# A graph network's last gather pass is rewritten as a dense product with a transposed byte matrix

### Which function is being tuned?

```python
def L1(x, ...):                       # four times
    hw = h @ Ws[l]
    agg = zeros.at[dst].add(enorm * hw[src])
    agg = agg + self_norm * hw + bs[l]
    ...                               # norm over everything, relu
def L2(mu, x, ...):
    h_mu = relu(mu @ W3.T)
    cat_feat = concatenate([h_x[dst], h_e, h_mu[dst]], axis=1)
    agg = relu(segment_sum(cat_feat, src) @ W4.T)
    return relu(h_x + h_mu + agg)
def L3(...):
    h = concatenate([seg_sum, seg_max, seg_mean, u], axis=1)
    return relu(h @ W1 + b1) @ W2 + b2
```

### What does the change do?

The matrix is built a second time with rows and columns exchanged (`adjt`). It is cleared in the first pass beside `adj`; its cells are computed behind those of `adj`; it is scattered by GpSimd in four quarters, one in each inner layer behind the gathers of that layer's virtual rows. The gather pass in source order and the run ends behind it are replaced by a fifth dense product, with the small network and the final sums between its blocks. The gathers of the attribute pass's run ends move behind the last quarter, since the cells now lie in that buffer.

```diff
@@ clearing, ScalarE's queue
             def adj_zero(row):
-                act.dma_start(adj[bass.ds(row, P), :].rearrange("p (a e) -> p a e", a=2), zero_half).then_inc(sem("adj_zero"), 16)
+                for t in (adj, adjt):
+                    act.dma_start(t[bass.ds(row, P), :].rearrange("p (a e) -> p a e", a=2), zero_half).then_inc(sem("adj_zero"), 16)
@@ SyncE
-            gather_pass(same_src, order_idx, runs, N4, NIT)
...
+            sp.wait_ge(sem("adjt_full"), 16 * TILES)
+            sp.wait_ge(sem("terms"), UE + NG2)
+            sp.wait_ge(sem("table_out"), TP + 16)
+            for g in range(NG2):
+                with sp.Fori(0, NK) as r:
+                    for i in range(NR):
+                        adj_in(UE + g, g, r, i, adjt)
+                if g:
+                    out_rows(g - 1)
+            out_rows(NG2 - 1)
@@ GpSimd
-            adj_out(TILES // 4, TILES)
-
+            adj_out(adj_cells, CELL, "adj_full", TILES // 4, TILES)
             pool.wait_ge(sem("adj_full"), 16 * TILES)
+            for l in range(LAYERS):
+                for s in range(3):
+                    pool.wait_ge(sem(f"layer_table{s}"), (l + 1) * (16 * PER_SLOT[s]))
+                    pool.sem_inc(sem("turns"), 1)
+                virtual_rows(srow)
+                adj_out(adjt_cells, CELLT, "adjt_full", l * TILES // LAYERS, (l + 1) * TILES // LAYERS)
+
+            pool.wait_ge(sem("adjt_full"), 16 * TILES)
...
-            gather_pass("fwd", N4 - NCH, 16 * NIT, 32, TP + 16)
-            runs_done(3)
-            pool.wait_ge(*dve_at("he_ready"))
-            ends(AG, runs64, endrow[1], 2 * NG)
+            pool.wait_ge(sem("table_out"), TP + 16)
+            pool.wait_ge(sem("terms"), UE + NG2)
+            virtual_rows(drow)
@@ TensorE
-            gather_pass(N4, NIT, beside=mlp)
+            pe.wait_ge(sem("terms"), UE + NG2)
+            for g in range(NG2):
+                def beside(r):
+                    if r == 2 and g:
+                        turned(g - 1)
+                    for m in range(2):
+                        for i in range(3):
+                            if r == MLP_AT[m] + 2 * i:
+                                mlp(g * 2 + m, i)
+                dense(UE + g, g % 2, g == 0, LAYERS, beside)
+            turned(NG2 - 1)
@@ VectorE
+            cell_of(CELL, srow, own_s, own_d)
+            cell_of(CELLT, drow, own_d, own_s)
...
+            for g in range(NG2):
+                for r in range(NK):
+                    to_bf16(UE + g, r)
+                    if g and r < 5:
+                        finish(g - 1, r)
+                    if g == 0 and r == NK // 2:
+                        virtual_terms(LAYERS)
+                    for m in range(2):
+                        if 0 <= r - MLP_AT[m] + 3 < 3:
+                            gather3(g * 2 + m, r - MLP_AT[m] + 3)
+                        if r == MLP_AT[m] + 4:
+                            store3(g * 2 + m)
```

More of the change, by code:

```diff
@@ L188, in gnn_kernel @@
         CS = sb("CS", [1, P + 1])
-        srow = sb("srow", [P, NV], I32)
-        srow_f = sb("srow_f", [P, NV])
+        srow, drow = (sb(n, [P, NV], I32) for n in ("srow", "drow"))
+        row_f = sb("row_f", [P, NV])
         vrow = sb("vrow", [P, NV])
@@ L324, in gnn_kernel @@
         assert NP - n_nodes < QW - 512
-        adj_cells = adj.rearrange("r (c o) -> (r c) o", o=1)
+        ZEROS = 16 * 2 * AB
+        adj_cells, adjt_cells = (t.rearrange("r (c o) -> (r c) o", o=1) for t in (adj, adjt))
         table_n = table.rearrange("(j p) d -> p j d", p=P)
@@ L423, in chunk_idx @@
                 sp.dma_start(IDX[:, i, :], a["src_q"][:, bass.ds(c * 8, 8)]).then_inc(sem(f"idx_in{i}"), 16)
[L425 to L428, removed]
             def gather_pass(masks, idx_load, dst, n0, done):
@@ L592, in _, with out_rows @@
             table_out(1)
-            gather_pass(same_src, order_idx, runs, N4, NIT)
[L594 to L602, removed]
+            def out_rows(g):
+                sp.wait_ge(sem("x_ready"), g + 1)
+                sp.dma_start(out[:, g * GW2:(g + 1) * GW2], X[:, g * GW2:(g + 1) * GW2]).then_inc(sem("out"), 16)
+            sp.wait_ge(sem("adjt_full"), 16 * TILES)
[8 more added lines that the diff above has]
+            out_rows(NG2 - 1)
             sp.wait_ge(sem("out"), 16 * NG2)
@@ L687, in _, with adj_out, virtual_rows @@
             ends(T, runs_l064, endrow[0], 0)
-            def adj_out(t0, t1):
+            def adj_out(cells, idx, full, t0, t1):
                 for t in range(t0, t1):
                     pool.indirect_dma_start(
-                        adj_cells, bass.IndirectOffsetOnAxis(ap=CELL[:, t:t + 1], axis=0),
-                        VAL[:, t:t + 1], None, bounds_check=CELLS - 1, oob_is_err=False).then_inc(sem("adj_full"), 16)
-            pool.wait_ge(sem("adj_zero"), 16 * AB)
+                        cells, bass.IndirectOffsetOnAxis(ap=idx[:, t:t + 1], axis=0),
+                        VAL[:, t:t + 1], None, bounds_check=CELLS - 1, oob_is_err=False).then_inc(sem(full), 16)
+            pool.wait_ge(sem("adj_zero"), ZEROS)
             pool.wait_ge(*dve_at("cells_ready"))
-            adj_out(0, TILES // 4)
+            adj_out(adj_cells, CELL, "adj_full", 0, TILES // 4)
+            pool.wait_ge(*dve_at("cells_t_ready"))
             runs_done(2)
             ends(AG, runs64, endrow[1], NG)
-            adj_out(TILES // 4, TILES)
+            adj_out(adj_cells, CELL, "adj_full", TILES // 4, TILES)
             pool.wait_ge(sem("adj_full"), 16 * TILES)
+            def virtual_rows(rows):
+                for k in range(NV):
+                    pool.indirect_dma_start(VT[:, k * D:(k + 1) * D], None, table,
+                                            bass.IndirectOffsetOnAxis(ap=rows[:, k:k + 1], axis=0)).then_inc(sem("vt_in"), 16)
+            for l in range(LAYERS):
[5 more added lines that the diff above has]
+            pool.wait_ge(sem("adjt_full"), 16 * TILES)
             for x in range(2):
@@ L819, in project_pairs @@
                 products(NG2 - 1)
[L821 to L837, removed]
             pe.wait_ge(*dve_at("consts"))
@@ L1061, in products, with dense @@
                             m = pe.matmul(PS[h * D:(h + 1) * D, base + c:base + c + w], stat(t), rhs[:, h * QW + c:h * QW + c + w],
-                                          start=start and t == 0, stop=False, skip_group_check=True)
+                                          start=start and t == 0, stop=stop and t == 2, skip_group_check=True)
                 return m
-            def dense(u, x, first, l):
+            def dense(u, x, first, l, beside=None):
                 base = 2 * x * 512
-                pe.wait_ge(sem("group_used"), u + 1)
+                if beside is None:
+                    pe.wait_ge(sem("group_used"), u + 1)
                 for K in range(AB):
                     i, r = K % NR, K // NR
+                    if beside is not None and i == 0:
+                        beside(r)
                     if i in BY_ACT:
@@ L1079, in dense @@
                         pe.wait_ge(sem("virt_ready"), l + 1)
-                    products(lambda t: VT3[:, t, (K - NJ) * D:(K - NJ + 1) * D], RING[i], base, x, False, False).then_inc(sem("ring_free"), 1)
+                    products(lambda t: VT3[:, t, (K - NJ) * D:(K - NJ + 1) * D], RING[i], base, x, False, beside is not None and K == AB - 1).then_inc(sem("ring_free"), 1)
             def own(g, x):
@@ L1138, in mlp, with turned @@
                     t.then_inc(sem("o3"), 1)
-            gather_pass(N4, NIT, beside=mlp)
+            def turned(g):
+                pe.wait_ge(sem("zl_ready"), (LAYERS + 2) * NG2 + g + 1)
+                for b in range(GT):
+                    o = 6 * 512 + b * P
+                    t = pe.transpose(PS[:, o:o + P], ZL[g % 2][:, b * P:(b + 1) * P], ident[:, :])
+                t.then_inc(sem("xl"), 1)
+            pe.wait_ge(sem("terms"), UE + NG2)
[9 more added lines that the diff above has]
+            turned(NG2 - 1)
         @block.scalar
@@ L1190, in attr_copy @@
                    .then_inc(sem("e_ready"), 1)
[L1192 to L1204, removed]
             def root(n):
@@ L1411, in to_bf16, with virtual_terms @@
                     act.copy(RING[i], RAW[i]).then_inc(sem("conv_a"), 1)
+            def virtual_terms(l):
+                act.wait_ge(sem("vt_in"), l * (16 * NV) + 16 * NV)
+                act.activation(VT3[:, 0, :], VT[:, :], ACT.Copy, scale=float(FULL)).then_inc(sem("vt_hi"), 1)
+                act.wait_ge(sem("vt_rest"), l + 1)
+                act.copy(VT3[:, 1, :], VR[:, :]).then_inc(sem("vt_mid"), 1)
             with act.Fori(0, LAYERS) as l:
@@ L1457, in mlp, with evacuate @@
                     act.activation(HS[:, GW:2 * GW], bank(7)[:, 0:GW], ACT.Relu, bias=l3b1[:, 0:1]).then_inc(sem("hs_ready"), 1)
-            gather_pass(N4 - NCH, 2 * NIT, beside=mlp)
+            act.wait_ge(sem("t_ready"), 1)
```

(162 more changed lines are left out.)

67 lines of the change are left out of this document (17 added, 50 removed).

### Where does the old version spend its time?

The page is one execution under the profiler, slowest core; times in us unless marked ns, Lnnn a source line. Parts: engine busy times, 40 slices in busy tenths (PEclk is TensorE's granted clock), DMA queues, the critical chain, the costliest instruction groups (busy, mean ns, idle before and its releaser), DMA issues. The chain is left out here.

```text
span 16389.2 us, 225841 instructions
## 1 busy us (share of the span) xinstructions
PE 7771.2 (47%) x60690; PEld 5609.2 (34%) x60690; DVE 5819.3 (36%) x10211; ACT 5112.8 (31%) x8214; POOL 7575.0 (46%) x7181
## 2 busy tenths in 40 slices
PE   3333332556556510530000556999999993221111
PEld 2222221555555510320000444656555563211110
DVE  5555553444444420321100453443444433211112
ACT  0111110333333310310000225888888881000000
POOL 6888886555555557147776002000000003566666
PEclk6555555666666655655555668999999995555555
DMA  4444443222222271740011555766676771222222
GB/s 137 136 141 136 138 139 93 64 64 66 66 65 65 64 47 31 191 102 0 15 21 23 136 139 139 206 190 205 190 206 190 205 205 40 51 55 55 57 56 50
DMA packets 2566525, 1712.19 MB, mean 104 GB/s; under 512 B 1443527, under 2 KB 2379053, under 8 KB 2566021
## 3 DMA queue, kind: packets, MB, share of 16 engines
q1 hardware_dynamic: 2183220, 1216.73, 29.3%
q0 software_dynamic: 229568, 212.09, 6.3%
q10 hardware_dynamic: 153360, 277.67, 4.6%
HBM read 1148.08 MB, written 557.48 MB: 104 GB/s over the span
## 5 line engine op out<-in xcount | busy, mean ns | idle before, releaser
L626 POOL DMA_INDIRECT G<-node_table,IDX x3328 | 3655.7, 1098 | 2540.2 <-DMA IDX<-dst_by_src 1345.4
L656 POOL DMA_INDIRECT records<-RT,IDX x1664 | 1688.1, 1014 | 1337.5 <-ACT RT L1286 832.4
L1061 PE MATMUL PS<-AG,T 128*64 128x512 bf16 (+1 forms) x17696 | 2052.4, 354 | 37.7 <-DVE RT L1972 27.6
L1411 ACT CAST AG<-AG 128x1792 bf16<-128x1792 uint8 x1176 | 1967.8, 1683 | 221.4 <-DMA AG<-adj 114.4
L692 POOL DMA_INDIRECT adj<-OH,EA x1664 | 1722.9, 1035 | 675.2 <-issue 576.6
L1952 DVE CAST AG<-AG 128x1792 bf16<-128x1792 uint8 x1176 | 1286.0, 1094 | 2004.9 <-PE PS L1061 1498.9
L1597 DVE TENSOR_TENSOR_SCAN S<-M,S,PS 128x512 f32<-128x512 bf16 x414 | 528.4, 1276 | 2128.4 <-remote 1187.2
L721 POOL DMA_INDIRECT AG<-node_table,srow x28 | 32.8, 1170 | 2680.2 <-issue 2680.2
L1061 PEld LDWEIGHTS PS<-AG,T 128*64 128x64 bf16 x17696 | 1002.1, 110 | 714.1 <-issue 34.4
L1061 PE MATMUL PS<-AG,RT 128*64 128x512 bf16 (+1 forms) x8848 | 1210.1, 353 | 0.9 <-issue 0.9
L1150 ACT COPY R<-PS 128x512 f32<-128x512 f32 x416 | 241.6, 585 | 2939.9 <-remote 1396.2
(11 more groups left out here) (332 smaller groups left out, 13959.3 us busy)
## 6 DMA issues: line engine op xcount, KB each, us to landing
AG<-adj SPq DMA_DIRECT2D x2940, 224.0 KB
adj<-Z ACTq DMA_DIRECT2D x105, 1568.0 KB
G<-records SPq DMA_DIRECT2D x624, 128.0 KB
M<-same_dst SPq DMA_DIRECT2D x416, 128.0 KB
fill_rows<-Z ACTq DMA_DIRECT2D x104, 512.0 KB
G<-node_table,IDX POOLq DMA_INDIRECT x3328
runs_l<-R SPq DMA_DIRECT2D x208, 256.0 KB
G<-fill_rows SPq DMA_DIRECT2D x208, 256.0 KB
```

Source lines behind the costliest of these rows:

```text
L626: pool.indirect_dma_start(G[:, i, q * D:(q + 1) * D], None, table, bass.IndirectOffsetOnAxis(ap=IDX[:, i, q:q + 1], axis=0)).then_inc(sem( ...
L656: pool.indirect_dma_start(rec, bass.IndirectOffsetOnAxis(ap=IDX[:, i, q:q + 1], axis=0), RT[:, i, q, :], None).then_inc(sem(f"scattered{i} ...
L1061: m = pe.matmul(PS[h * D:(h + 1) * D, base + c:base + c + w], stat(t), rhs[:, h * QW + c:h * QW + c + w], start=start and t == 0, stop=Fal ...
L1411: act.copy(RING[i], RAW[i]).then_inc(sem("conv_a"), 1)
```

### What were the times without the change?

| what | value |
|---|---|
| median of 3 runs | 16,424.99 us (16,402.96 to 16,426.1) |
| profiled execution | 16,391.01 us, span 16,389.2 us |
| busy in the span: TensorE, VectorE, ScalarE, GpSimd | 47%, 36%, 31%, 46% |
| moved by DMA | 1,712 MB, 104 GB/s over the span |
| scatter of `adj` (line 692) | 1,664 instructions, first 6,087 us, last 8,979 us |
| last slice of 410 us with TensorE busy over 90% | ends at 13,520 us |

### Did it help?

Change in run time: +3.2%.

The changed kernel takes 16,950.74 us (median of 8 runs, 16,928.45 to 16,970.21) against 16,424.71 us (8 runs beside it): 1.0322 times as long, 95% interval 1.0311 to 1.0334. The prediction was 15,815 us.

The account below looks back on a forecast made before the run. It took GpSimd's 1,664 indirect gathers and the run-end gathers to bound the last stretch (2,740 us). Sum: 16,425 - 1,760 (gathers replaced) + 1,080 (scatters) + 70 (clearing, cells) = about 15,815 us, range 15,100 to 16,450.

Parts of the forecast that it names:

- The step that failed: Four inner layers: scattered elements alternate with byte-stream packets, the stream falls to half or two thirds; 270 us more per layer, 1,080 in all.
- The row that misled: First matrix's scatters in the kernel before: attribute chunks took 34 us each beside them, 5 us without, read as clogged transfers.
- The other side, as named: Layers beside scatters: stream gets only about a sixth, clock falls, each layer loses 470 us; about 16,615 us, slower 0.14.
- the upper bound of 450 us per layer: Four layers beside the scatters: top of the bounds 100 and 450 around the estimated 270 us more per layer.
- 580 us for a layer's scatters: GpSimd in each layer: 416 scatters take 580 us of 882, from 650 in 900 us, so their time fits.
- The quiet part: The sum's terms apart from the scatters' 1,080 us: 1,760 us removed at the last stretch, 70 us added.
- 1,760 us removed: Last stretch: 2,740 us of gathers give way to a fifth product of about 840 us plus some 140 us.
- The 70 us for the second clearing and the second cell computation: Clearing in the first pass, limited by GpSimd, 30 us; cell computation on VectorE before the third pass, 40 us.
- The 882 us that it called a layer's period: Four inner layers: one layer's period is 882 us, its stream set by TensorE.

### Why was the prediction wrong?

It foretold a gain of 610 us (15,815 us); the kernel lost 526 us.

**The main cause.** GpSimd's unbroken strings of indirect transfers, 416 in each layer at one per 1.34 us on average, nearly stop TensorE: it starts one instruction per 1.4 us, so a block of 24 instructions takes 34 us instead of 1.1, and each layer grows from 890 to 1,443 us on average, by nearly the 557 us that its string lasts. Without the scatters the kernel took 14,678 us; with all of them, each waiting for its share of the byte stream (one per 2.0 us), 14,756 us. Number, kind and size of the transfers are the same in that last run; what differs is the spacing and the wait that makes it. Waits that were met long before, one per eight transfers, left the kernel at 16,903 us. It is the unbroken rate that costs, not the transfer.

**The step that failed.** The prediction made the scatters a load on bandwidth: "I take a queue that alternates one scattered element (at most 0.17 us) with one packet of the byte stream". From that the stream would keep half or two thirds while they last, at a cost of 270 us per layer, 450 at most. The measured 553 us lie above the bound, four layers together 2,210 us in place of 1,080, for it wasn't a share of the stream that was lost. TensorE's starts were held up, with no wait for data between them, and the stream stopped because nobody asked for it.

**The row that misled.** The prediction took the attribute chunks' 34 us beside the first matrix's scatters, against 5 us without, for clogged transfers. They fit 24 instructions of TensorE at 1.4 us. The test was to be had: chunks with 16 instructions beside the same scatters, in pass 3, took 21 us (14 in 300 us). Divided by TensorE's instructions the two stages agree, 1.4 and 1.3 us each; divided by bytes they don't, 20 and 29 GB/s. Divided by SyncE's issues they agree nearly as well, 6.8 and 7.5 us each (133 in 900 us, 40 in 300 us), so the row speaks for slow starts and leaves open whose.

**The other side, as named**, was a stream at a sixth of its rate: a layer that loses 470 us and a kernel of 16,615 us, with 0.14 for a slower kernel. It had the sign right, 336 us too little and the reason wrong. The range was also narrower than its own terms: with the upper bound of 450 us per layer the sum gives 16,425 - 1,760 + 1,800 + 70 = 16,535 us, and the range ended at 16,450. The bound that needs no sharing rule is that the layers stand still while the scatters last: 4 x 580 us = 2,320 us, with the prediction's own 580 us for a layer's scatters, and 16,425 - 1,760 + 2,320 + 70 = 17,055 us. That belonged inside the range.

**What was right.** The quiet part: the prediction had 1,760 us removed and 70 added, 1,690 us in all; without the scatters the kernel was 1,653 us shorter than the one before. The 70 us for the second clearing and the second cell computation are borne out as far as the profiles go: in the nine profiles with the change the last scatter into the first matrix comes 20 to 107 us later than in the kernel before. (The 882 us that it called a layer's period are an idle time; the period was 890 us.) One thing that the sum left out is the 98 gathers of the attribute pass's run ends, now behind the last string. They hold TensorE up for 134 us (14,851 to 14,985 us in the changed kernel, 47 matmuls in 130 of them), and for about as long without the scatters (60 matmuls in 100 us beside them). But in the kernel before they stood ahead of the first layer, and that stretch became shorter: from the last scatter into the first matrix to the first layer's gathers it took 1,039 us before and 930 in the changed kernel. The two nearly cancel.

**What it wasn't.** TensorE's code: as a loop, with 87 instead of 391 instruction packets fetched, the kernel took 16,973 us. GpSimd's code: as a loop 16,884 us. Missing waits in its stream: with waits that are met long before, 16,903 us. Byte writes to memory: as byte reads 16,911 us.

**What stays open** is what the starts of the engines share with the indirect transfers. The runs show that it builds up over tens of microseconds and clears in a pause, that it strikes gathers and scatters alike, and that it isn't TensorE's instruction fetch; they don't name it. Nor do they say how wide the spacing must be: at 1.42 us on average (211 in 300 us, GpSimd's loop) the layers were as slow as ever, at 2.0 us they weren't, and nothing between was run beside them. Every time here has a recorded span and clock beside it, so no run tells whether the recording itself has a part in it.

### What carries over to other kernels?

That GpSimd has time to spare is not reason enough to move a string of indirect transfers beside TensorE's work: let each wait for a counter of the work it runs beside, so that it is spread over the whole of it (here one wait per transfer turned 16,951 into 14,756 us). When a stage slows beside such a string, divide its time by the instructions of each engine before bandwidth is blamed. And where a cost has no known mechanism, let the range include the case that nothing overlaps.

### What did the runs show that was not expected?

- A byte-wide indirect transfer costs the layers next to nothing at one per 2.0 us (some 5 us per layer of 416, and 78 us at most in the whole kernel) and 1.3 to 1.4 us each at one per 1.34 us (2,196 us for 1,664 by the ratios 1.0322 and 0.8985, 2,273 us by the medians). In groups of eight with pauses the kernel took 15,573 us, 816 us more than one by one, at the same number per layer.
- TensorE is not alone. GpSimd's own register moves take 691 ns by the median in the strings and 29 ns when the scatters are spaced. First the changed kernel with the strings of both matrices, then 1,000 us of the layers of the spaced one (min/median/max in ns):

```profile
L693 POOLq MOVE  x3328: 4/691/1409, 6129.7 to 14848.0; - x196
```

```profile
L693 POOLq MOVE  x469: 29/29/29, 10001.0 to 10999.7; - x157
```

- SyncE's issue of one input transfer took 0.7 or 1.4 us in the kernel before beside the first matrix's scatters (8,304 to 8,353 us), and 0.38 to 0.51 us after them (9,153 to 9,165 us).
- The Trainium skill (DMA: Bandwidth & Descriptors, Queues, rings and completion order) says that each DMA engine takes turns between its queues, packet by packet. Spaced, the two kinds of traffic do share the engines without loss, 204 GB/s beside 149 scatters in 300 us and 205 GB/s without; what an unbroken string does to the stream by itself no run here shows, since TensorE had stopped asking for it.
